# TensorE turns over unread products while it waits in the first and the last group

**Profiler page.** How to read it: one execution, slowest core, us unless ns; L and a number is a source line. 1 busy time by engine, 2 the same in 40 slices (tenths; PEclk the granted TensorE clock), 3 DMA queues, 4 the chain that set the end, 5 groups by cost and what they waited for, 6 DMA issues and landing times.

```text
span 1509.4 us, 30413 instructions
## 1 busy us (share of the span) xinstructions
PE 1421.4 (94%) x11637; PEld 1222.4 (81%) x11637; DVE 1124.9 (75%) x2694; ACT 903.1 (60%) x1648; POOL 389.3 (26%) x367
## 2 busy tenths in 40 slices
PE   7889999999999999999999999999999999998753
PEld 6778788888888888888888888888888888887642
DVE  4455677878787877878787787878778786887564
ACT  4555566666666566566666656666666666665432
POOL 4111221404231240423123041313205131322221
PEclk9999999999999999999999999999999999999775
DMA  4000000001010000001000000100000010000000
GB/s 166 1 29 1 29 2 15 30 2 42 1 35 6 14 28 14 28 0 42 0 14 28 14 28 0 42 0 14 28 14 28 0 42 0 14 14 1 15 15 14
DMA packets 29338, 30.41 MB, mean 20 GB/s; under 512 B 1808, under 2 KB 28176, under 8 KB 29296
## 3 DMA queue, kind: packets, MB, share of 16 engines
q1 hardware_dynamic: 28672, 29.43, 5.9%
q0 software_dynamic: 624, 0.40, 0.1%
HBM read 21.44 MB, written 8.39 MB: 20 GB/s over the span
## 4 chain that ended last, share of the span: by engine, by line
PE 82%; DVE 11%; ACT 3%; issue 3%; POOL 1%; DMA 0%; SPq 0%; DVEq 0%; ACTq 0%; POOLq 0%
PE psA L500 39%; PE psB L500 9%; PE psC L515 7%; PE psA L540 6%; PE psB L515 6%; PE psA L591 3%; DVE tr L1053 2%; PE psB L601 2%; PE psB L658 2%; PE psB L712 2%; PE psC L765 2%; PE psB L701 2%; DVE h_tok L1083 1%; PE psB L643 1%; PE psC L601 1%
## 5 line engine op out<-in xcount | busy, mean ns | idle before, releaser
L373 POOL TENSOR_TENSOR hl<-tr,hh 128x512 fp32r<-128x512 f32 x96 | 122.6, 1296 | 398.3 <-ACT hh L850 398.3
L838 ACT COPY tz<-psA 128x512 f32<-128x512 f32 x96 | 56.3, 587 | 142.8 <-PE psA L500 142.8
L1048 DVE TENSOR_TENSOR al<-psA,ah 128x512 fp32r<-128x512 f32 x96 | 62.3, 686 | 89.5 <-ACT ah L833 89.3
L1053 DVE SCALAR_TENSOR_TENSOR tr<-tr,h 128x512 f32<-128x512 f32 x96 | 86.2, 908 | 40.6 <-ACT tr L846 40.5
L380 POOL TENSOR_TENSOR ln_rsA<-ln_veA,minus_half 128x4 f32<-128x4 f32 x16 | 16.5, 1030 | 342.7 <-DVE ln_nmA L1101 342.7
L846 ACT ACTIVATE tr<-psA,bias_r 128x512 f32<-128x512 f32 x96 | 66.2, 690 | 59.3 <-PE psA L500 59.3
L861 ACT ACTIVATE th<-psA,bias_h 128x512 f32<-128x512 f32 x96 | 66.0, 688 | 43.8 <-PE psA L500 43.6
L1040 DVE TENSOR_TENSOR hl<-h,hh 128x512 fp32r<-128x512 f32 x96 | 64.7, 688 | 35.9 <-ACT hh L828 33.1
L1065 DVE TENSOR_TENSOR th<-th,h 128x512 f32<-128x512 f32 x96 | 65.9, 686 | 25.9 <-ACT th L861 25.9
L500 PE MATMUL psA<-hh,u3h 128*128 128x512 f32 x192 | 81.5, 425 | 1.5 <-DVE al L1048 1.4
L500 PE MATMUL psA<-ah,w5h 128*128 128x512 f32 x192 | 78.3, 408 | 4.8 <-DVE tz L1059 4.8
(11 more groups left out here) (231 smaller groups left out, 4586.4 us busy)
## 6 DMA issues: line engine op xcount, KB each, us to landing
x_in<-in_x_dram SPq DMA_DIRECT2D x16, 512.0 KB, 3.8
x_res<-in_x_dram SPq DMA_DIRECT2D x16, 512.0 KB, 3.3
out_dram<-y SPq DMA_DIRECT2D x16, 512.0 KB, 3.0
probs<-in_L_gnn_w_w_dram SPq DMA_DIRECT2D x2, 512.0 KB, 5.7
y<-in_L_gnn_w_qkv_dram SPq DMA_DIRECT2D x2, 384.0 KB, 10.7
probsT<-in_L_gnn_u_w_dram SPq DMA_DIRECT2D x2, 256.0 KB, 6.8
probsT<-in_L_gnn_w_w_dram SPq DMA_DIRECT2D x1, 512.0 KB, 7.4
pre<-in_L_gnn_Wv_dram SPq DMA_DIRECT2D x1, 256.0 KB, 9.1
```

Of the source, the lines that this page charges most:

```text
L373: nc.gpsimd.tensor_tensor(rhl[:, f, :], rh[:, f, :], rhh[:, f, :].bitcast(F32), ALU.subtract).then_inc(rhl_ready.s, 1)
L1048: TT(al[:, f, :], psA[:, f, :], f32(ah[:, f, :]), ALU.subtract).then_inc(al_ready.s, 1)
L1053: nc.vector.scalar_tensor_tensor(out=rh[:, f, :], in0=tr[:, f, :], scalar=1.0, in1=h[:, f, :], op0=ALU.add, op1=ALU.mult).then_inc(rh_read ...
```

**Timings so far.**

| what | value |
|---|---|
| median of 3 runs | 1512.33 us (1510.3 to 1512.9) |
| profiled execution | 1511.33 us, its span 1509.4 us, granted clock 0.972 |
| PE busy | 1421.4 us, 94%, 11637 matmuls |
| DVE busy | 1124.9 us, 75% |
| ACT busy | 903.1 us, 60% |
| POOL busy | 389.3 us, 26% |
| PE on the chain that ended last | 82% |

**Task.**

```python
def reference(x, adj, ...):            # x: 128 graphs x 64 nodes x 256, float32
    # L0: three steps of a gated graph network (in_mat = out_mat = adj)
    #     a = adj @ h; z, r = sigmoid(..), hv = tanh(..); h = (1 - z) * h + z * hv
    x = _layernorm(x + _L0_gnn_ref(x, adj, adj, ...), axis=-1)
    # L1: rel = adj.T * (q @ k.T), each row divided by its norm, then rel @ v
    x = _layernorm(x + _L1_gnn_ref(x, adj, ...), axis=-1)
    # L2: attention of 8 heads under the mask adj, a projection, o + layernorm(o)
    x = _layernorm(x + _L2_gnn_ref(x, ..., adj), axis=-1)
    # L3: e = leaky_relu(s1[i] + s2[j]) * adj, att = softmax(e), elu(att @ h + beta * h)
    x = _layernorm(x + _L3_gnn_ref(x, W, a, beta, adj), axis=-1)
    return x
```

**Change tried.** Two helpers issue k matmuls of 128x512 out of the weight tile w3h into a bank that nothing reads at that point; the next real product there overwrites it. spin_first does it for group 0 alone, into psC; spin_last for group 15 alone, into psA, once stream A's last read of psA is over. The calls stand ahead of existing waits; 26 products are issued in group 0 and 125 in group 15. Nothing else changes.

```diff
+            def spin(bank, k):
+                for _ in range(k):
+                    nc.tensor.matmul(bank, w3h[:, 0, 0:P], w3h[:, :, :].rearrange("p c o -> p (c o)"), start=True, stop=True)
+
+            def spin_first(g, k):
+                if first(g):
+                    spin(psC[:, 1, :], k)
+
+            def spin_last(g, k):
+                if isinstance(g, int) and g == GROUPS - 1:
+                    pe.wait_ge(pre1_ready.s, pre1_ready.at(g, 2))
+                    spin(psA[:, 0, :], k)
             def neighbours(g, step):
                 if step > 0:
+                    spin_first(g, 6 if step == 2 else 0)
                     pe.wait_ge(htok_ready.s, htok_ready.at(g, 2 * step))
             def turn_h(g, step):
                 for f in range(H):
+                    spin_first(g, (0, 4, 6)[step])
                     pe.wait_ge(hn_ready.s, hn_ready.at(g, H * step + f + 1))
             def turn_y(g, n):
                 if n == 1:
                     pe.wait_ge(norm2_copied.s, norm2_copied.at(g, 2))
+                    spin_last(g, 28)
                 turn(g, n, (y1, y2)[n], ln_out[n], 0, (pair0, pair1)[n], yT_ready)
             def turn_c(g, n):
+                spin_last(g, (7, 40)[n])
                 if n == 0 and not first(g):
             def scores(g, n):
                 if n == 0:
+                    spin_last(g, 6)
                     pe.wait_ge(qk_copied.s, qk_copied.at(g, 4))
             def turn_probs(g, n):
                 for r in range(R):
+                    spin_last(g, (11, 0, 5, 0)[r])
                     pe.wait_ge(exp_ready.s, exp_ready.at(g, r + 1))
             def project(g, n):
+                spin_last(g, 13)
                 for t in range(T):
             def products_s2(g, n):
+                spin_last(g, 5)
                 pe.wait_ge(s_ready.s, s_ready.at(g, 2 * T))
             def turn_att(g, n):
+                spin_last(g, 10)
                 pe.wait_ge(att_ready.s, att_ready.at(g, 2))
```

**Forecast.** TensorE, nearly always busy at clock 1.00, was taken to bound the middle. Last-group terms of 10.7 us and first-group terms of 1.8 and 1.4 made 13.9; less 2.6, 1512.3 - 11.3 = 1501.0 us, range 1496.5 to 1506.

**Outcome.** The kernel now needs 0.72% less time.

| | before | after |
|---|---|---|
| median | 1511.32 us (1508.07 to 1514.17, 6 runs) | 1499.88 us (1496.57 to 1504.45, 6 runs) |
| profiled execution, its span | 1511.33 us, 1509.4 us | 1504.45 us, 1502.5 us |
| granted clock over the span | 0.972 | 0.990 |
| PE busy, matmuls | 1421.4 us, 11637 | 1444.3 us, 11788 |

The ratio of after to before is 0.9928, 95% interval 0.9909 to 0.9948: about 11 us less, a gain of 0.7% that is clear of the noise. TensorE is busy for 23 us longer in a kernel that takes less time.

What follows compares the result with a forecast made beforehand.

Steps and rivals of the forecast that it cites:

- allowance of 2.6: Whole kernel: 2.6 us taken off the 13.9 us sum for short waits that stay and a clock held only in part.
- Where it acts.: Acts where one group runs alone and TensorE's clock falls to 0.50 waiting; does nothing in the middle, where TensorE is busy.
- The stages of 24 matmuls, 4.8 us: Last group, projection and attention's hidden product: 24 matmuls take 2.84 us instead of 4.45, three times on the chain, 4.8 us.
- Transposes and products after the wait of 7.46 us, 2.2 us: Last group: eight transposes after that wait and the products behind them gain about 2.2 us, since copies between hide part.
- Turned probabilities, 0.8 us: Last group: the second half of the turned probabilities gains 0.8 us.
- Sums of logits, turned attention, last mix, 2.9 us: Last group: these three gain about 2.9 us together, estimated as half of their time at half clock.
- They should delay next to nothing, and hold the clock.: Added batches, each shorter than its wait: 28 take 6.4 us in 7.46, 40 take 9.2 in 10.19.
- First group, 3.2 us: First group: neighbour sums of 3.68 us gain half, 1.8; the next group's start some 1.4, since part waits for DVE.
- The way to the other side, 1524 us,: Clock falls anyhow, products take 0.43 us each, batches overrun their waits, kernel near 1524 us; chance 0.04 slower by over 0.2%.

**Why the prediction was right, and where its terms were off.**

The main cause: in the first and the last group TensorE waits for other engines, its clock falls to the lower of its two levels in the wait, and the real matmuls behind the wait run at half speed on the path that sets the end. The unread products keep the clock up. The number that shows it: with the same 151 products in the same places, but of 16 columns, the kernel took 1510.99 us against 1510.84 before (ratio 1.0005, 0.9992 to 1.0018), and with all 512 columns 1499.88 against 1511.32.

The total. Forecast was 11.3 us less, 1501.0; measured 11.4 less by the medians, 1499.88, inside the range of 1496.5 to 1506. It was a sum of 13.9 less an allowance of 2.6, and the allowance was needed: nearly each term came out a little smaller than the arithmetic of half speed.

- *Where it acts.* Forecast: only where one group runs alone. So it was: the middle took 1200.8 us in four of six traces. It was 2.1 us longer with the whole change and 3.5 longer with the last group's products alone, but not with the first group's alone, nor when only the 5 products before the logit sums were left out. So no part of the change goes with it in these single executions. With the last group's products alone the kernel took 1502.97 us (ratio 0.9949), with the first group's alone 1507.12 (0.9974); the product of the two, 0.9923, is the whole change's 0.9928 within its interval.
- *The stages of 24 matmuls, 4.8 us.* Measured 4.0: 4.48, 4.43 and 4.45 us became 2.86, 3.35 and 3.14. The forecast took 2.84 for each at full clock, from a stage that stands straight behind other matmuls, as the first of the three does. The other two start out of an idle stretch: that takes 3.13 or 3.14 at full clock, and the second also pauses behind its first three matmuls, whose operand comes in pieces.
- *Transposes and products after the wait of 7.46 us, 2.2 us.* Measured 1.4: from the start of ACT's normalisation to the end of those products 13.4 us before (1419.06 to 1432.45) and 12.0 after (1420.48 to 1432.48). At half clock the transposes were the slow link. At full clock ACT is: TensorE stands 0.16 us before each tile, and 0.24 before the first product. Half the time of a stage is won only as long as the stage stays the slowest link.
- *Turned probabilities, 0.8 us.* Measured 0.65, from ACT's start on the third quarter's exponentials to the 24 matmuls (2.66 and 2.01 us).
- *Sums of logits, turned attention, last mix, 2.9 us.* The last two brought 2.4, as forecast: from ACT's copy of the hidden product to the end 20.7 us became 18.3. The sums brought nothing in the traced execution.
- *"They should delay next to nothing, and hold the clock."* Held for the two large batches: 28 took 6.64 us in a wait of 7.46, and 40 took 9.24 in one of 10.19. It failed at one batch, and here lies the step that missed: between the 40 products and the next real work TensorE had 1.11 us of idleness and then short gaps between the transposes, the clock dropped there, and the 5 products before the sums of logits ran at half clock, 2.35 us for the five against 1.41 at full clock, on the chain. The sums started 0.5 us late, and their gain (0.43 us in the kernel with the last group's products alone, 6.53 to 6.10) went into that. It was chance in part: with the same batches and gaps, the clock stayed at 1.00 there in the two traces of the kernels with the last group's products alone and with those 5 left out. With the 5 left out the sums started 0.5 us earlier, but the clock fell in the wait that the 5 had filled, the sums took 1.12 us instead of 0.68 and the 24 matmuls behind them 4.77 instead of 3.14. So in these single executions the 5 cost half a microsecond where the clock had dropped, and the work behind them had its clock back.
- *A second batch that overran.* The 6 products before the last transposes of the first group delayed them by 0.6 us: counted from POOL's third low part of r * h they start at 9.24 us, 8.68 in the kernel before. It cost nothing, since the work after them waits for DVE and starts at 12.99 us against 12.95.
- *First group, 3.2 us.* The traces give 1.8 us for the whole change against before; the three executions with the products are 2.6 us shorter there, on average, than the three without or with narrow ones (129.3 against 131.9). The median of the kernel with them alone gives 3.9 (2.1 to 5.6). In the traces of before and of the whole change both terms fell short: 0.9 us of the forecast 1.8 came from the neighbour sums, since TensorE then waits 0.78 us for DVE (from their start to POOL's next low part of r * h 10.80 us became 9.89), and 0.9 of the forecast 1.4 from the stages up to POOL's next (25.21 and 24.32). In the two other traces without working products there the first of these stretches took 11.9 us, 2.0 more than with them. So the total is right in size, and its two terms are not measured finer.
- *The way to the other side, 1524 us,* rested on a clock that falls in spite of the products. In the traces it fell so in one batch of 5 only.

The Trainium skill, TensorE: Matmul & The Clock Gate, Terms, puts the penalty of the lowered clock at about the time spent at it times the part of the clock that is missing. By that page 84 us at half clock before (0.028 x 2 x 1509.4) and 30 us after (0.010 x 2 x 1502.5) would make 27 us of gain, an estimate. The measured 11 is less than half of that. In the first 100 and the last 130 us of the kernel before, the windows of 4 us that lie wholly at 0.50 add up to 44 us, and TensorE was busy for 19.5 of them; part of that work, such as the transposes behind the wait of 10.19 us, hid behind DVE. Only the busy time on the chain counts. The same page (Wait — 56ns, not 53.3ns?) has matmuls issued back to back at half clock start as far apart as their columns divided by 1.2 GHz; the traces agree, with starts 0.21 us apart for 256 columns and 0.43 for 512.

Still open: whether the products ahead of the second neighbour sums, or ahead of group 14's last projection, which still runs at half clock for the most part (21 matmuls in 4.01 us), would pay as well. It was not tried.

**What to carry to other kernels.**

Where an engine that idles has its clock lowered, look at the granted clock of each stretch at the ends of the run, and count only the real work that runs at the low level on the chain, not the whole time at it. A batch of unread products shorter than the wait at full clock delayed nothing here where the clock held, and cost 0.5 us in one place where it had dropped. Expect less than the arithmetic of half speed wherever the next engine is nearly as slow as the stage that is sped up: 1.4 us of a hoped-for 2.2 at one such stage, 0.9 of 1.8 at another. A batch of instructions is not enough in itself: 16 columns each did nothing here where 512 held the clock.

**What the runs showed of the hardware that was not expected.**

- Issuing matmuls did not hold the clock when they were narrow. 28 products of 16 columns ran for 3.87 us in a row, and the clock was 0.88 in the window of 4 us in which they ran and 0.50 in the next. With 512 columns it stayed at 1.00.
- The same code gets another clock in another execution. The second neighbour sums, before which no kernel has any product, ran with a granted clock of 0.57, 0.50 and 0.62 in the 4 us from 36 us on in three traces, and 1.00 in the three others. This is part of the 3.5 us of spread in the first 48 us. The kernel with the last group's products alone kept its clock at 1476 us, where the whole change lost it (1.00 against 0.57), with the same batches of the last group ahead of it.
- The middle has a second pace now and then: most stores lie 87.2 us apart, and now and then two neighbours lie 88.4 apart; in the trace of the whole change the clock was 1.00 there, and TensorE waited 0.95 us for DVE before the projection, where it did not wait before. Two of six traces have it. What sets it off was not looked into.
